# Feed-forward stage on one wide gelu buffer and one wide y buffer, with shorter scale chains

### What does this kernel compute?

```python
def activation_quant(x):
    scale = 127.0 / clip(max(abs(x), axis=-1), 1e-5, None)
    return clip(round(x * scale), -128, 127) / scale

h = concatenate([tok(x), txt], axis=1)
h = h + attention(layernorm(h))          # q*scan(k*v)/sum(q*scan(k)), then w_out
z = bitlinear(layernorm(h), w1, b1)      # bitlinear: activation_quant(x) @ ternary(w).T + b
z = gelu(z)                              # 2048 wide
z = layernorm(z, gamma, beta)
h = h + bitlinear(z, w2, b2)
```

### What was edited?

The gelu output and y get one buffer each, in place of two that alternate by step. Bias and gelu work on 1024 columns at a time, from two neighbouring PSUM banks; the squares and the centring work on 2048. The last two groups of the first product are split and placed later in TensorE's order, and the second half of the second product goes ahead of them; the division goes ahead of the second bias. Each quantiser's scale takes a maximum with a product and a reciprocal. The epsilon of norms 1 and 2 is added by GpSimd.

```diff
+            def rstd_of(t, var, var_sem, ve, ve_sem, dst, dst_sem):      # GpSimd; norms 1 and 2
+                pool.wait_ge(var_sem, t + 1)
+                nc.gpsimd.tensor_tensor(ve, var, eps, ADD).then_inc(ve_sem, 1)
+                rstd(t, ve, ve_sem, dst, dst_sem)
...
-                for j in range(FG):                                      # ScalarE, square3_of
-                    nc.scalar.activation(square_out[:, 512 * j:512 * j + 512],
-                                         ff[half][:, 512 * j:512 * j + 512], ACT.Square, bias=neg_mean3,
-                                         accum_out=squares3[:, j:j + 1]).then_inc(squared3, 1)
+                nc.scalar.activation(square_out, g_ff, ACT.Square, bias=neg_mean3, accum_out=square3
+                                     ).then_inc(squared3, 1)
...
+            def gelu(t, g):
+                act.wait_ge(gpre_ready, 2 * t + g + 1)
+                part = g_ff[:, 1024 * g:1024 * g + 1024]
+                nc.scalar.activation(part, part, ACT.Gelu, accum_out=sums3[:, g:g + 1]).then_inc(gelu_ready, 1)
...
                 if has(s, 0):                                            # ScalarE, step
-                    gelu(s, half, (0,))
+                    gelu(s, 0)
                 if has(s, 1) and has(s, 2):
                     carry(s + 1)
-                if has(s, 0):
-                    gelu(s, half, (1,))
                 if has(s, 1):
                     den_out(s + 1)
-                if has(s, 0):
-                    gelu(s, half, (2, 3))
-                    square3_of(s, half)
                 if has(s, 2):
                     xT_out(s + 2)
+                if has(s, 0):
+                    gelu(s, 1)
+                    square3_of(s)
...
-                V.tensor_scalar(ve1, mean1[:, 1:2], LN_EPS, None, ADD).then_inc(ve1_ready, 1)
-                V.tensor_scalar(ve2, mean2[:, 1:2], LN_EPS, None, ADD).then_inc(ve2_ready, 1)
...
-                V.tensor_scalar(am2, amx2, QUANT_EPS, None, MAX).then_inc(am2_ready, 1)
+                V.tensor_scalar(am2, amx2, QUANT_EPS, 1.0 / 127.0, MAX, MULT).then_inc(am2_ready, 1)
                 dve.wait_ge(am2_ready, t + 1)
-                V.reciprocal(ra2, am2).then_inc(ra2_ready, 1)
-                V.tensor_scalar(r1, am2, w_mean[:, 0:1], 1.0 / 127.0, MULT, MULT).then_inc(r1_ready, 1)
-                dve.wait_ge(ra2_ready, t + 1)
-                V.tensor_scalar(sc2, ra2, 127.0, None, MULT).then_inc(sc2_ready, 1)
+                V.reciprocal(sc2, am2).then_inc(sc2_ready, 1)
+                V.tensor_scalar(r1, am2, w_mean[:, 0:1], None, MULT).then_inc(r1_ready, 1)
...
+                dve.wait_ge(ff1_done, 4 * t + 2 * g + 2)                 # bias1
+                part = slice(1024 * g, 1024 * g + 1024)
+                V.scalar_tensor_tensor(g_ff[:, part], pair[:, :], r1, b1_bc[:, part], MULT, ADD
+                                       ).then_inc(gpre_ready, 1)
...
-                V.tensor_reduce(sum3, sums3, AX.X, ADD).then_inc(sum3_ready, 1)
-                V.tensor_scalar(neg_mean3, sum3, -1.0 / FF, None, MULT).then_inc(mean3_ready, 1)
+                V.tensor_scalar(neg_mean3, sums3[:, 0:1], sums3[:, 1:2], -1.0 / FF, ADD, MULT
+                                ).then_inc(mean3_ready, 1)
...
-                for j in range(FG):                                      # norm3
-                    part = ff[half][:, 512 * j:512 * j + 512]
-                    dve.wait_ge(squared3, 4 * t + j + 1)
-                    V.scalar_tensor_tensor(part, part, neg_mean3, gamma_bc[:, 512 * j:512 * j + 512], ADD, MULT
-                                           ).then_inc(yg_ready, 1)
-                V.tensor_reduce(square3, squares3, AX.X, ADD).then_inc(square3_ready, 1)
-                dve.wait_ge(square3_ready, t + 1)
+                wait_reuse(dve, z3_T, 2 * t)
+                V.scalar_tensor_tensor(y_ff, g_ff, neg_mean3, gamma_bc, ADD, MULT).then_inc(yg_ready, 1)
+                dve.wait_ge(squared3, t + 1)
...
                 if has(s, 0):                                            # VectorE, step
-                    bias1(s, half, (0, 1))
+                    bias1(s, 0)
                 if has(s, 1):
                     invert(s + 1)
-                if has(s, 0):
-                    bias1(s, half, (2, 3))
                 if has(s, 2):
                     norm1_apply(s + 2, half)
                 if has(s, -1):
                     residual2(s - 1, 1 - half)
-                if has(s, 0):
+                if has(s, 1):
+                    divide(s + 1)
+                if has(s, 0):
+                    bias1(s, 1)
                     mean3(s)
-                if has(s, 1):
-                    divide(s + 1)
-                if has(s, 0):
-                    norm3(s, half)
+                    norm3(s)
...
-                if has(s, 0):                                            # TensorE, step
-                    first_product(s, (2, 3))
                 if has(s, -1):
                     second_product(s, (2, 3))
+                if has(s, 0):
+                    first_product(s, (2,))
                 if has(s, 2):
...
                     transpose_xn(s + 2)
...
                     ins.then_inc(spread_done, 1)
+                if has(s, 0):
+                    first_product(s, (3,))
+                if has(s, 1):
                     pe.wait_ge(outT_ready, s + 2)
```

More of the change, by code:

```diff
@@ L100, in early_fusion_kernel @@
         w2_raw = arena[:, 1, :]
-        ff = [arena[:, 0, 0:FF], arena[:, 0, FF:2 * FF]]
-        z3_half = [low_half(ff[0]), low_half(ff[1])]
+        g_ff = arena[:, 0, 0:FF]
+        y_ff = arena[:, 0, FF:2 * FF]
+        z3_half = low_half(y_ff)
         yqT = arena[:, 0, 2 * FF:2 * FF + FF // 2].bitcast(bf16).rearrange("p (f n) -> p f n", f=FC)
@@ L145, in early_fusion_kernel @@
         neg_mean3, sum3, rstd3, ve3 = col(12), col(13), col(14), col(15)
-        am2, ra2, sc2, am3, ra3, sc3, inv3 = (col(16 + i) for i in range(7))
+        am2, sc2, am3, sc3, inv3 = (col(16 + i) for i in range(5))
+        eps = col(21)
         r1 = col(23)
@@ L154, in early_fusion_kernel @@
         stats2 = col(54, 6)
-        sums3, squares3 = col(60, 4), col(64, 4)
+        sums3 = col(60, 2)
         square3 = col(68)
         den_inv = col(96, HEADS)
-        banks = [ctx.enter_context(nc.psum_tensor(f"bank{i}", [P, 512], f32)) for i in range(8)]
-        ps_t, ps_q, ps_k, ps_v, ps_f0, ps_f1, ps_o, ps_s = banks
+        banks = [ctx.enter_context(nc.psum_tensor(f"bank{i}", [P, 512], f32)) for i in range(4)]
+        pair = ctx.enter_context(nc.psum_tensor("bank_pair", [P, 2 * 512], f32))
+        banks += [ctx.enter_context(nc.psum_tensor(f"bank{i}", [P, 512], f32)) for i in (6, 7)]
+        ps_t, ps_q, ps_k, ps_v, ps_o, ps_s = banks
+        ps_f0, ps_f1 = pair[:, 0:512], pair[:, 512:1024]
         ps_f = [ps_f0, ps_f1]
@@ L194, in early_fusion_kernel @@
         xc_ready = sem("xc_ready"); amx2_ready = sem("amx2_ready"); am2_ready = sem("am2_ready")
-        ra2_ready = sem("ra2_ready"); sc2_ready = sem("sc2_ready"); z1_ready = sem("z1_ready"); ident_ready = sem("ident_ready")
+        sc2_ready = sem("sc2_ready"); z1_ready = sem("z1_ready"); ident_ready = sem("ident_ready")
         z1_T = sem("z1_T"); xqT_ready = sem("xqT_ready"); h1b_ready = sem("h1b_ready")
         ff1_done = sem("ff1_done"); gpre_ready = sem("gpre_ready"); gelu_ready = sem("gelu_ready")
-        sum3_ready = sem("sum3_ready"); mean3_ready = sem("mean3_ready"); squared3 = sem("squared3")
-        square3_ready = sem("square3_ready"); ve3_ready = sem("ve3_ready"); rstd3_ready = sem("rstd3_ready")
+        mean3_ready = sem("mean3_ready"); squared3 = sem("squared3")
+        ve3_ready = sem("ve3_ready"); rstd3_ready = sem("rstd3_ready")
         yg_ready = sem("yg_ready"); y_ready = sem("y_ready"); amx3_ready = sem("amx3_ready")
-        am3_ready = sem("am3_ready"); ra3_ready = sem("ra3_ready"); sc3_ready = sem("sc3_ready")
+        am3_ready = sem("am3_ready"); sc3_ready = sem("sc3_ready")
         z3_ready = sem("z3_ready"); z3_T = sem("z3_T"); yqT_ready = sem("yqT_ready")
@@ L341, in _ @@
             nc.gpsimd.memset(ident[:, :], 0.0).then_inc(gp_const, 1)
+            nc.gpsimd.memset(eps, LN_EPS)
             nc.gpsimd.memset(neg_half, -0.5).then_inc(gp_const, 1)
@@ L404, in step @@
                 if begin:
-                    rstd(0, ve1, ve1_ready, rstd1, rstd1_ready)
+                    rstd_of(0, mean1[:, 1:2], mv1, ve1, ve1_ready, rstd1, rstd1_ready)
                 if has(s, 0):
@@ L414, in step @@
                 if has(s, 2) and not begin:
-                    rstd(s + 2, ve1, ve1_ready, rstd1, rstd1_ready)
+                    rstd_of(s + 2, mean1[:, 1:2], mv1, ve1, ve1_ready, rstd1, rstd1_ready)
                 if has(s, 1):
@@ L425, in step @@
                 if has(s, 1):
-                    rstd(s + 1, ve2, ve2_ready, rstd2, rstd2_ready)
```

(115 more changed lines are left out.)

### What did one profiled run look like?

One profiled execution on the slowest core, in us unless ns is written; L12 is line 12 of the kernel. 1 busy time (PEld: TensorE's weight loads), 2 busy tenths in 40 slices (PEclk: granted clock), 3 DMA queues, 4 the chain that ended last, 5 costly groups with the idle time before them and its releaser, 6 DMA issues.

```text
span 731.4 us, 13290 instructions
## 1 busy us (share of the span) xinstructions
PE 590.5 (81%) x4776; PEld 446.9 (61%) x4798; DVE 611.2 (84%) x1056; ACT 406.2 (56%) x703; POOL 345.3 (47%) x302
## 2 busy tenths in 40 slices
PE   0307468879999999899899899999999999999453
PEld 0205356648578587587587586687587577668221
DVE  6997498478898899899999998888898889888842
ACT  1608326153575665755755755755765666575442
POOL 3574792575695686776776865420121111111100
PEclk9999688889999999999999999999999999999876
DMA  6941011400101111111101101101001001100000
GB/s 224 410 199 30 1 43 37 167 15 16 40 20 30 30 30 29 29 29 29 29 20 38 21 22 45 20 26 44 15 16 30 19 12 29 29 10 6 15 15 12
DMA packets 29541, 34.31 MB, mean 47 GB/s; under 512 B 18004, under 2 KB 19412, under 8 KB 28604
## 3 DMA queue, kind: packets, MB, share of 16 engines
q1 hardware_dynamic: 29068, 30.63, 13.9%
q10 hardware_dynamic: 432, 3.15, 1.2%
HBM read 24.07 MB, written 10.96 MB: 48 GB/s over the span
## 4 chain that ended last, share of the span: by engine, by line
PE 49%; DVE 25%; issue 10%; ACT 2%; POOL 1%; DVEq 0%; POOLq 0%; ACTq 0%
PE bank L1066 18%; PE bank L1139 10%; PE bank L1080 8%; PE bank L1094 7%; DVE arena L878 3%; DVE small L883 3%; PE bank L1117 3%; DVE attn_work L798 2%; DVE arena L900 2%; DVE arena L812 2%; PE bank L973 2%; PE bank L1041 2%; DVE arena L868 1%; ACT arena L524 1%; PE bank L1006 1%
## 5 line engine op out<-in xcount | busy, mean ns | idle before, releaser
L1066 PEld LDWEIGHTS bank<-xT,wqkv_sb 128*128 128x128 f32 x2016 | 230.2, 193 | 9.7 <-issue 9.6
L1066 PE MATMUL bank<-xT,wqkv_sb 128*128 128x128 f32 x2016 | 230.7, 276 | 0.0
L399 POOL TENSOR_TENSOR small<-small 128x1 f32<-128x1 f32 x63 | 36.0, 571 | 245.9 <-DVE small L872 140.5
L1139 PE MATMUL bank<-wout_sb,arena 128*128 128x512 f32 x168 | 82.2, 634 | 19.5 <-DVE arena L812 19.5
L1080 PE MATMUL bank<-w2T,arena 128*128 128x512 bf16 x315 | 77.9, 390 | 7.4 <-ACT arena L524 6.3
L538 ACT ACTIVATE arena<-arena,small 128x1024 f32<-128x1024 f32 x42 | 49.9, 1234 | 58.9 <-DVE small L893 58.9
L854 DVE SCALAR_TENSOR_TENSOR arena<-bank,small,arena 128x512 f32<-128x512 f32 x84 | 61.9, 747 | 24.0 <-PE bank L1094 22.0
L1094 PE MATMUL bank<-w1T,arena 128*128 128x512 bf16 x335 | 79.8, 381 | 1.2 <-ACT arena L531 1.0
L551 ACT ACTIVATE arena<-arena,small 128x512 bf16<-128x512 f32 x84 | 59.6, 710 | 26.8 <-DVE small L861 26.8
L559 ACT ACTIVATE arena<-arena 128x512 f32<-128x512 f32 x84 | 52.7, 627 | 32.2 <-DVE arena L854 28.9
L792 DVE TENSOR_TENSOR_SCAN attn_work<-decay_pattern,attn_work 128x544 f32<-128x544 f32 x42 | 69.4, 1692 | 0.0
(11 more groups left out here) (148 smaller groups left out, 1039.5 us busy)
## 6 DMA issues: line engine op xcount, KB each, us to landing
arena<-in_L_ffn_w_dram SPq DMA_DIRECT2D x2, 4096.0 KB, 22.1
h_sb<-token_rows SPq DMA_DIRECT2D x21, 256.0 KB
out_dram<-arena SPq DMA_DIRECT2D x20, 256.0 KB
token_rows<-kst SPq DMA_DIRECT2D x16, 256.0 KB, 2.6
wqkv_sb<-in_L_attn_w_qkv_dram SPq DMA_DIRECT2D x1, 3072.0 KB, 25.0
token_rows<-in_txt_dram SPq DMA_DIRECT2D x1, 1232.0 KB
w1T<-in_x_dram SPq DMA_DIRECT2D x1, 1024.0 KB, 5.6
wout_sb<-in_L_attn_w_out_dram SPq DMA_DIRECT2D x1, 1024.0 KB, 19.1
```

The lines of the kernel that those rows point to most:

```text
L1066: ins = nc.tensor.matmul(bank[:, f * P:(f + 1) * P], wqkv_sb[:, k, w0 + f * P:w0 + (f + 1) * P], xT[:, k, :], start=(k == 0), stop=(k == D ...
L1139: ins = nc.tensor.matmul(ps_o[:, :], outT[:, k * P:(k + 1) * P], wout_sb[:, k, :], start=(k == 0), stop=(k == DC - 1))
```

### What were the times without the change?

| | |
|---|---|
| median of 3 runs | 730.8 us |
| the profiled execution: time, span | 733.14 us, 731.4 us |
| TensorE matmul busy | 590.5 us, 81% |
| VectorE busy | 611.2 us, 84% |
| ScalarE busy | 406.2 us, 56% |
| GpSimd busy | 345.3 us, 47% |
| chain that ended last | PE 49%, DVE 25%, issue 10%, ACT 2%, POOL 1% |

### What was predicted before the run?

VectorE and TensorE, both nearly full, bound the token-row steps: minus 0.6, plus 2.1 and 1.5 us of VectorE idling within it, minus 0.4 make plus 1.1 us, plus 10 us over about nine; 741 us, range 727 to 750.

### What happened to the run time?

The kernel now needs 2.1% more time.

The changed kernel takes 747.17 us (745.36 to 748.13 in 4 runs) against 731.15 us: a ratio of 1.0211, 95% interval 1.0193 to 1.0229. It is slower, and the time lies inside the range of the prediction. Its profiled execution took 745.36 us, with a span of 743.4 us.

What follows compares the result with a forecast made beforehand.

Steps and rivals of the forecast that it cites:

- the scale with beta: After the output projection: bias, gelu, mean, square and rstd follow in series, so it begins some 6.5 us after, not 4.3: plus 2.1.
- The stretch from the query sum to the projection: From query sum to output projection, 6.5 us: residual 2 and division no longer wait behind the last gelu, 0.6 us off.
- Each token-row step: Steps where GpSimd makes token rows, 28.2 us each: plus 1.1 us for about nine at full clock, plus 10 us.
- The quantisers and the moved epsilons: In VectorE's stretch from projection to next query sum: they give back about 0.4 us.
- The later steps: Steps after the token rows, TensorE's loop tighter: VectorE's delay eats the 0.6 us and more, plus 0.2 us for nine steps.
- The strongest rival: Whole loop: TensorE alone bounds it, the delay hides, 0.6 us gained over 20 steps, about 719 us; chance of faster 0.22.
- the early and the later steps: Early steps at a low clock, bound by TensorE: gain perhaps 1 us together; later steps: plus 0.2 us for nine.

### Why was the prediction right, and where it was not?

The main cause: the second half of bias and gelu became one operation of 1024 columns each, behind the last product, and the mean, the squares and all that follows wait for it. VectorE's query sum then comes later, TensorE waits longer for it, and TensorE's clock falls behind that wait. With that half alone cut back to two groups of 512, the first of them ahead of the division, and the rest of the change kept, the kernel took 725.63 us, 21.5 us less than the changed kernel's 747.17 us; against the kernel before, run beside each, that is a ratio of 0.9902 (0.9865 to 0.9940) and not 1.0211. With the wide half kept and only TensorE's wait filled with matmuls whose result nothing uses, it took 734.86 us: most of the 16 us lost came by way of the clock.

- Bias, gelu, mean, squares and rstd now stand in series behind the last product, and the prediction had the scale with beta start 2.1 us later. The mechanism was right and the size a little too large: over the nine steps it starts 5.99 us behind the output projection on average, not 4.44 us, so 1.5 us later. With 512 columns there it was 5.19 to 5.22 us.
- The stretch from the query sum to the projection was to get 0.6 us shorter, since residual 2 and the division no longer wait behind the last gelu. With the clock kept by the filled wait it takes 5.3 us from the denominator in four of the nine steps, not 6.35 us, and 6.4 us in the other five: 0.4 us less on average. In those five VectorE waits 1.45 to 1.53 us for GpSimd's reciprocal root before norm 1 (L774), and TensorE 0.9 us for norm 1. Five of the nine steps of the changed kernel show VectorE's wait too; one of them:

```profile
336.42 0.55 POOL L411 TENSOR_TENSOR small<-small 128x1 f32<-128x1 f32 x1
...
337.00 1.40 DVE L774 TENSOR_SCALAR xn<-h_sb,small 128x512 f32<-128x512 f32 x1 [1.45 <-POOL small L411]
...
338.55 0.63 PE L962 MATMUL bank<-ident,xn 128*128 128x128 f32 x4 [0.89 <-DVE xn L774]
```

- Each token-row step was to get 1.1 us longer, counted at full clock. VectorE's own part was 0.9 us: with TensorE's wait filled, nine such steps took 261.3 us against 253.1 us before. The changed kernel took 270.8 us for them. This step of the prediction failed: it counted the engines' loops at full clock and left out that the clock could fall. TensorE waited 1.6 to 2.45 us for the query sum, and in five of the nine steps it was granted less behind that wait: 0.94 or 0.89 over the step, where the kernel before has 1.00 over all nine. The second half of the second product then took 2.40 to 3.58 us, not 1.89 us. Six matmuls in that wait, whose result nothing uses, brought the clock of these steps to 1.00 and the time to 734.86 us. In the kernel before, where the clock of these steps was 1.00 already, they made it 6 us slower. In the step from 401.73 us the granted clock was 0.51 over the 5.25 us behind the wait, the lower of the two levels, 1.2 GHz. The Trainium skill says in "TensorE: Matmul & The Clock Gate", section "What's actually happening", that the clock has two levels, 1.2 and 2.4 GHz; the trace agrees: 3.58 against 1.89 us is a factor of 1.9.
- The quantisers and the moved epsilons were to give back 0.4 us. In the token-row steps they gave back nothing: from the scale with beta to the next key map it was 8.95 us before and is 9.03 us after. VectorE has fewer operations there, but norm 2 and the quantiser's rounding run beside GpSimd's work and take longer by what was saved. By form in the token-row steps, the rounding (L845, then L846), norm 2 (L830, then L834) and norm 1 (L768, then L774), before and then after:

```profile
L845 DVE TENSOR_SCALAR arena<-arena,small 128x512 f32<-128x512 f32 x9 | 8.5, 947 | 0.3
...
L830 DVE TENSOR_SCALAR arena<-arena,small 128x512 f32<-128x512 f32 x9 | 7.8, 865 | 0.0
...
L768 DVE TENSOR_SCALAR xn<-h_sb,small 128x512 f32<-128x512 f32 x10 | 5.7, 573 | 0.0
```

```profile
L774 DVE TENSOR_SCALAR xn<-h_sb,small 128x512 f32<-128x512 f32 x10 | 13.0, 1303 | 9.3 <-POOL small L411 9.3
L846 DVE TENSOR_SCALAR arena<-arena,small 128x512 f32<-128x512 f32 x9 | 11.2, 1247 | 0.0
L834 DVE TENSOR_SCALAR arena<-arena,small 128x512 f32<-128x512 f32 x9 | 10.4, 1152 | 0.0
```

  In the later steps, with GpSimd nearly idle, the same three take 0.46, 0.49 and 0.54 us after the change (norm 1, rounding, norm 2), and the stretch did get shorter, from 8.1 to 8.2 us to 7.7 us. In every token-row step, before and after, norm 2 and the rounding start while a GpSimd operation of 512 columns runs, and end 0.27 to 0.29 us after it ends. Starting earlier therefore did not let them end earlier. The rounding, before and then after:

```profile
430.51 1.07 POOL L387 TENSOR_TENSOR kprod<-coef,tab 128x512 f32 x1
...
430.88 0.98 DVE L845 TENSOR_SCALAR arena<-arena,small 128x512 f32<-128x512 f32 x1
```

```profile
354.10 1.07 POOL L393 TENSOR_TENSOR kprod<-coef,tab 128x512 f32 x1
354.20 1.25 DVE L846 TENSOR_SCALAR arena<-arena,small 128x512 f32<-128x512 f32 x1
```

  The Trainium skill ("SBUF — State Buffer", section "Who interferes with whom") says that VectorE in a two-port mode and GpSimd block each other, and that such an operation can enter one; the rows agree. Which mode these operations ran in no run shows, and no run took GpSimd's work away.
- The later steps were to lose 0.2 us each. They gained 0.5 us (25.3 against 25.9 us). The term taken too small was the stretch from the denominator to the projection: 0.6 us was taken off, 1.05 us came (5.21 against 6.26 us), and from the projection to the next denominator they lost 0.5 us. TensorE does not bound these steps alone: it waits 1.30 to 1.37 us in each for ScalarE's copy of the transposed, quantised y (L536), behind VectorE's later scale. With half of the last bias and gelu it waits 0.63 us there, and the step takes 24.8 us.
- The strongest rival was that TensorE alone bounds the loop, the delay hides and the time is 719 us. The later steps came near its 0.6 us a step; the token-row steps went the other way. That the forecast of 741 us was close is in part luck: with the clock kept the same loop gave 734.86 us, less than forecast because the early and the later steps won more than expected, and the fall of the clock, which the forecast did not have, made up for it.

Taking the new order back did not help. With the order of before and the wide operations kept, the kernel took 746.81 us, at a clock of 1.00 in the token-row steps: there the wide bias waits for both products and holds up norm 1 and the division, 7.26 us from denominator to projection and not 6.35 us. The new order alone, put into the kernel before with its operations of 512 columns, took 782.37 us. So the two cannot be priced apart: each without the other is slower than the kernel before. With the epsilons alone back on VectorE the changed kernel took 749.79 us. What stays open is why the clock fell in some steps and not in others after the same wait. The mean clock of a whole execution agrees over executions (0.94 in four of the changed kernel, 0.96 in six with the wait filled), but which steps lose it was read in one execution of each kernel.

### What carries over to other kernels?

Merging operations saves busy time (a bias of 1024 columns took 1.28 us here, two of 512 columns 1.49 us; the whole change made VectorE 22.5 us less busy), but a merged operation starts when its last input is there and ends before its first consumer starts. Keep wide what has slack and narrow what stands behind the last producer of a loop: the first half of the bias could be wide here, the second not. When a change makes the matmul engine wait longer in every step, look at the granted clock too; the wait can cost more behind it than in itself.

### What did the runs show of the hardware?

The granted clock fell in steps with a wait of 1.68 to 2.45 us, the longest that TensorE had in them; it fell in some steps and not in others with the same wait (2.45 us and 1.00 in the step from 222.00 us, 2.45 us and 0.94 in that from 280.66 us). In the step from 401.73 us it was 1.00 in the wait and 0.51 in the 5.25 us behind it. Matmuls without use, put into the wait, were worth 12 us; in the kernel before, which kept its clock without them, they cost 6 us. One VectorE operation of 512 columns, norm 1 of the changed kernel, took 0.46 us with GpSimd nearly idle and up to 1.41 us beside a GpSimd operation of 512 columns, and then ended 0.28 to 0.29 us after that operation.
